# Seven block products instead of eight for token chunks 2 and 3 of the gate/up stage

**Profiler page.** One profiled execution on the slowest core, in us unless ns is written; L12 is line 12 of the kernel. 1 busy time (PEld: TensorE's weight loads), 2 busy tenths in 40 slices (PEclk: granted clock), 3 DMA queues, 4 the chain that ended last, 5 costly groups with the idle time before them and its releaser, 6 DMA issues.

```text
span 983.6 us, 14029 instructions
## 1 busy us (share of the span) xinstructions
PE 956.6 (97%) x4696; PEld 460.1 (47%) x4696; DVE 772.9 (79%) x1445; ACT 581.7 (59%) x852; POOL 99.4 (10%) x132
## 2 busy tenths in 40 slices
PE   6999999999999999999999999999999979999997
PEld 5566565644444444444444444444444434444443
DVE  7869676567888888888888888888888679888865
ACT  4543435576666666666666666666666556655542
POOL 0039960000000000000000000000000000000000
PEclk8999999999999999999999999999999989999999
DMA  6120200120111111111111111111131864444421
GB/s 259 50 86 1 86 0 22 43 86 2 66 65 64 64 64 45 61 64 64 64 64 64 64 43 46 61 64 64 64 123 70 340 248 152 151 150 149 149 96 45
DMA packets 18311, 85.15 MB, mean 87 GB/s; under 512 B 2272, under 2 KB 3552, under 8 KB 12512
## 3 DMA queue, kind: packets, MB, share of 16 engines
q1 hardware_dynamic: 18272, 84.62, 23.7%
HBM read 65.21 MB, written 18.35 MB: 85 GB/s over the span
## 4 chain that ended last, share of the span: by engine, by line
PE 81%; DVE 11%; ACT 5%; issue 2%; DMA 1%; DVEq 0%; SPq 0%; ACTq 0%
PE ps L680 42%; PE ps L853 15%; PE ps L828 4%; PE ps L511 2%; PE ps L559 2%; PE ps L515 2%; PE ps L513 2%; PE ps L538 2%; DVE gu_in L1012 2%; ACT gu_w L1508 2%; DVE work L1205 1%; PE ps L524 1%; PE ps L528 1%; PE ps L526 1%; ACT work L1586 1%
## 5 line engine op out<-in xcount | busy, mean ns | idle before, releaser
L680 PE MATMUL ps<-xn,gu_w 128*128 128x512 f16 x1680 | 378.4, 379 | 2.1 <-DVE work L1217 1.6
L680 PEld LDWEIGHTS ps<-xn,gu_w 128*128 128x128 f16 x1680 | 162.9, 98 | 203.8 <-DVE work L1217 10.6
L1586 ACT ACTIVATE work<-work 128x512 f32<-128x512 f32 (+1 forms) x88 | 55.4, 629 | 121.7 <-DVE work L1235 98.8
L1205 DVE SCALAR_TENSOR_TENSOR work<-work 128x512 f16<-128x512 f32 (+1 forms) x120 | 83.1, 692 | 4.1
L680 PE MATMUL ps<-xn,gu_s 128*128 128x512 f16 x336 | 79.4, 379 | 0.0
L680 PE MATMUL ps<-tx,gu_s 128*128 128x512 f16 x336 | 76.1, 379 | 0.4 <-DVE work L1212 0.4
L1198 DVE TENSOR_SCALAR work<-work 128x512 f32<-128x512 f32 (+1 forms) x120 | 50.8, 423 | 28.6 <-ACT work L1586 27.3
L1586 ACT ACTIVATE work<-ps,descale 128x512 f32<-128x512 f32 x32 | 21.9, 685 | 71.3 <-PE ps L828 70.5
L853 PE MATMUL ps<-xn,tx 128*128 128x512 f16 x256 | 61.9, 386 | 0.0
L853 PE MATMUL ps<-xn,gu_in 128*128 128x512 f16 x256 | 60.5, 379 | 0.0
L1513 ACT ACTIVATE gu_w<-gu_in,to_unit_n 128x1024 f16<-128x1024 f32 x42 | 48.2, 1148 | 17.0 <-DVE gu_in L1012 17.0
(11 more groups left out here) (185 smaller groups left out, 1659.9 us busy)
## 6 DMA issues: line engine op xcount, KB each, us to landing
gu_in<-w_gu SPq DMA_DIRECT2D x21, 1024.0 KB, 4.8
down_in<-w_down SPq DMA_DIRECT2D x7, 1408.0 KB, 7.2
spill<-act_q SPq DMA_DIRECT2D x19, 512.0 KB, 2.6
xn<-spill SPq DMA_DIRECT2D x4, 2048.0 KB, 11.4
tx<-x_feat SPq DMA_DIRECT2D x8, 1024.0 KB, 5.6
gu_in<-x_tok SPq DMA_DIRECT2D x8, 512.0 KB, 4.0
gu_w<-x_tok SPq DMA_DIRECT2D x8, 512.0 KB, 6.5
out<-tx SPq DMA_DIRECT2D x16, 256.0 KB, 2.9
```

What stands on the lines that cost most here:

```text
L680: mm = nc.tensor.matmul(ps[:, bank, :], w[k], x[k][part], start=(start and k == 0 and part == 0), stop=(k == HK - 1 and part == 1), skip_g ...
L1205: nc.vector.scalar_tensor_tensor(sgn[r, buf, :], tmp[r], ONES_DOWN, sgn[r, buf, :], ALU.subtract, ALU.mult).then_inc(signed_ok, 1)
L1586: nc.scalar.activation(mag[r, buf, :], src, ACT.Abs, scale=scale).then_inc(mag_ok, 1)
```

**Old kernel.**

| | before |
|---|---|
| time, median of 3 runs | 983.41 us (982.73 to 984.63) |
| the profiled execution's own time | 985.41 us |
| its span | 983.6 us |
| PE busy | 956.6 us, 97%, 4696 matmuls and transposes |
| DVE busy | 772.9 us, 79% |
| ACT busy | 581.7 us, 59% |
| POOL busy | 99.4 us, 10% |
| chain of waits that ended last | PE 81%, DVE 11%, ACT 5% |
| of it L680, the gate/up matmuls | 42% |

**Reference program.**

```python
xn = _layernorm(x, axis=-1)
x = x + attn(xn, Wqkv, bqkv, Wo, bo) + ffn(xn, w_gate, w_up, w_down)

# attn
qkv = jnp.einsum('bsc,cf->bsf', x, Wqkv) + bqkv
attn = softmax((q @ k.T) * d ** -0.5)
return (attn @ v) @ Wo + bo

# ffn
xf = x.astype(jnp.float32) / 128.0
gate = jnp.einsum('bsh,ih->bsi', xf, w_gate)
up = jnp.einsum('bsh,ih->bsi', xf, w_up)
inter = jax.nn.silu(gate) * up
inter_q = jnp.trunc(jnp.clip(inter * 128.0, -128.0, 127.0)).astype(jnp.int8)
down = jnp.einsum('bsi,hi->bsh', inter_q.astype(jnp.float32), w_down)
return jnp.trunc(jnp.clip(down * 128.0, -128.0, 127.0)).astype(jnp.int8)
```

**Change tried.** Unit 1 of each gate/up tile uses the seven block products too. Its token sums are made once, into `tx[:, 1]`: three by GpSimd, in 104 instructions on 256 columns (`more_token_sums`), and one by VectorE over half of `xn[:, 3]`, in 20 instructions on 512 columns within the first full tile (`other_sum`), between VectorE's other work. GpSimd does them once all four chunks are normalised, between its reductions for the first tiles. The QKV weight parts, which lay in `tx[:, 1]`, are put into the down weights' buffer, the second half of `gu_s` and a part of `attn_t` that is still unused. TensorE, VectorE and ScalarE get the waits for the sums. At the end of the gate/up stage one projection stands ahead of the last tile's `up_1_second`. In the down stage the load of the third tile's weights is issued after three stores of the first tile, not before them.

```diff
-        down_in = sb("down_in", [P, DN + DT * P], F32)
+        spare = sb("spare", [P, DN + DT * P + CH], F32)
+        down_in = spare[:, 0:DN + DT * P]
+        t1_work = spare[:, DN + DT * P:DN + DT * P + CH].rearrange("p (r s) -> p r s", r=2)
...
-        wqkv_hi = sums1[:, 0:NF * GU].rearrange("p (f k c) -> p f k c", f=NF, k=KT)
-        wqkv_lo = sums1[:, NF * GU:2 * NF * GU].rearrange("p (f k c) -> p f k c", f=NF, k=KT)
+
+
+
+        in_spare = spare[:, 0:6 * GU // 2].bitcast(F16).rearrange("p (f k c) -> p f k c", f=6, k=KT)
+        in_sums = gu_s[:, 1, :, :, :].rearrange("p a k c -> p (a k c)").rearrange("p (f k c) -> p f k c", f=2, k=KT)
+        v_hi, v_lo = in_spare[:, 2:4, :, :], in_spare[:, 4:6, :, :]
+        w_hi = [in_spare[:, 0, :, :], in_spare[:, 1, :, :], in_sums[:, 0, :, :], in_sums[:, 1, :, :],
+                in_spare[:, 2, :, :], in_spare[:, 3, :, :]]
+        w_lo = [attn_t[:, f // 2, f % 2, 2 * CH:4 * CH].rearrange("p (k c) -> p k c", k=KT) for f in range(2 * DT)]
+        w_lo += [in_spare[:, 4, :, :], in_spare[:, 5, :, :]]
...
+        T1_STEPS = T_STEPS + 26 * HK
...
-                if first:
-                    load_down(h + 2)
-                store(h, par, [0])
-                if not first:
-                    load_down(h + 2)
-                store(h, par, range(1, B))
+                store(h, par, range(B - 1 if first else 1))
+                load_down(h + 2)
+                store(h, par, range(B - 1 if first else 1, B))
...
+            def more_token_sums(k):
+
+                for e in range(2):
+                    base = T_STEPS + 26 * k + 13 * e
+                    cols = slice(e * CH // 2, (e + 1) * CH // 2)
+
+                    def x(c, part, kt):
+                        return xn[:, c, part, kt, cols]
+
+                    def t(i, part):
+                        return tx[:, 1, i, part, k, cols]
+
+                    w0, w1 = t1_work[:, 0, :], t1_work[:, 1, :]
+                    nc.gpsimd.tensor_tensor(w0, x(2, 0, k), x(2, 1, k), ALU.add).then_inc(t_step, 1)
+                    nc.gpsimd.tensor_tensor(w1, x(3, 0, k), x(3, 1, k), ALU.add).then_inc(t_step, 1)
+                    pool.wait_ge(t_step, base + 2)
+                    nc.gpsimd.tensor_tensor(w1, w1, w0, ALU.subtract).then_inc(t_step, 1)
+                    pool.wait_ge(t_step, base + 3)
+                    nc.gpsimd.tensor_tensor(w0, x(3, 0, HK + k), x(3, 1, HK + k), ALU.add).then_inc(t_step, 1)
+                    nc.gpsimd.tensor_copy(t(0, 0), w1).then_inc(t_step, 1)
+                    pool.wait_ge(t_step, base + 4)
+                    nc.gpsimd.tensor_tensor(w0, w0, w1, ALU.subtract).then_inc(t_step, 1)
+                    pool.wait_ge(t_step, base + 5)
+                    nc.gpsimd.tensor_tensor(t(0, 1), w1, t(0, 0), ALU.subtract).then_inc(t_step, 1)
+                    pool.wait_ge(t_step, base + 6)
+                    nc.gpsimd.tensor_copy(t(1, 0), w0).then_inc(t_step, 1)
+                    pool.wait_ge(t_step, base + 8)
+                    nc.gpsimd.tensor_tensor(w1, x(2, 0, HK + k), x(2, 1, HK + k), ALU.add).then_inc(t_step, 1)
+                    nc.gpsimd.tensor_tensor(t(1, 1), w0, t(1, 0), ALU.subtract).then_inc(t_step, 1)
+                    pool.wait_ge(t_step, base + 9)
+                    nc.gpsimd.tensor_tensor(w1, w1, w0, ALU.subtract).then_inc(t_step, 1)
+                    pool.wait_ge(t_step, base + 11)
+                    nc.gpsimd.tensor_copy(t(2, 0), w1).then_inc(t_step, 1)
+                    pool.wait_ge(t_step, base + 12)
+                    nc.gpsimd.tensor_tensor(t(2, 1), w1, t(2, 0), ALU.subtract).then_inc(t_step, 1)
+                    pool.wait_ge(t_step, base + 13)
+
             pool.wait_ge(xhi_ok, 2 * TT)
             pool.wait_ge(xlo_ok, 2 * TT)
             for k in range(HK):
                 token_sums(k)
-            for n in range(IT + HT):
+            reduce_max(QKV, 1)
+            pool.wait_ge(xhi_ok, B * TT)
+            pool.wait_ge(xlo_ok, B * TT)
+            more_token_sums(0)
+            low_parts(0, 0)
+            reduce_max(1 + QKV, 0)
+            more_token_sums(1)
+            low_parts(1, 1)
+            more_token_sums(2)
+            more_token_sums(3)
+            for n in range(2, IT + HT):
...
-            SUMS = (True, False)
+            SUMS = (True, True)
...
-                    if isinstance(n, int):
-                        pe.wait_ge(t_step, T_STEPS)
+                if isinstance(n, int):
+                    pe.wait_ge(t_step, T1_STEPS if p else T_STEPS)
 
                 def low():
                     with pe.If_ne(tile_low[par], 0):
                         if SUMS[p]:
-                            if isinstance(n, int):
+                            if isinstance(n, int) and p == 0:
                                 pe.wait_ge(t3_ok, 16)
+                            elif isinstance(n, int):
+                                pe.wait_ge(t3_step, 5 * HK)
...
             gate_up(1, 1, first=True)
+            pe.wait_ge(t3_step, 5 * HK)
...
-            up_1_second(NI, 1, 1)
             pe.wait_ge(inter_ok, B * NI)
             project(1, 0)
+            up_1_second(NI, 1, 1)
...
+            def other_sum(k):
+
+                w0, w1 = sig1[:, 1, :], part5[:, 1, :]
+                dve.wait_ge(t_step, T_STEPS + 26 * k + 15)
+                if k > 0:
+                    dve.wait_ge(t3_step, 5 * k)
+                nc.vector.tensor_tensor(w0, xn[:, 3, 0, k, :], xn[:, 3, 0, HK + k, :], ALU.subtract).then_inc(t3_step, 1)
+                nc.vector.tensor_tensor(w1, xn[:, 3, 1, k, :], xn[:, 3, 1, HK + k, :], ALU.subtract).then_inc(t3_step, 1)
+                dve.wait_ge(t3_step, 5 * k + 2)
+                nc.vector.tensor_tensor(w0, w0, w1, ALU.add).then_inc(t3_step, 1)
+                dve.wait_ge(t3_step, 5 * k + 3)
+                nc.vector.tensor_copy(xn[:, 3, 0, k, :], w0).then_inc(t3_step, 1)
+                dve.wait_ge(t3_step, 5 * k + 4)
+                nc.vector.tensor_tensor(xn[:, 3, 1, k, :], w0, xn[:, 3, 0, k, :], ALU.subtract).then_inc(t3_step, 1)
+
             def first_half(n, par, before, prepare):
 
                 if before is not None:
                     gate_1(*before)
+                else:
+
+                    dve.wait_ge(t3_ok, 16)
+                    dve.wait_ge(gu_ready, B)
+                    other_sum(0)
                 gate_0(n, 0, par)
                 if before is not None:
                     up_1(*before)
                     inter_1(*before)
+                else:
+                    other_sum(1)
                 if prepare:
                     gu_max(n + 1, 1 - par)
                 else:
@@ -1278,6 +1359,8 @@
                 if before is not None:
                     quantise_1(*before)
                     inter_0(*before)
+                else:
+                    other_sum(2)
...
-            def second_half(n, par, prepare):
+            def second_half(n, par, prepare, first):
...
+                if first:
+                    other_sum(3)
...
+                if isinstance(n, int) and n == 1 and p == 1:
+
+                    act.wait_ge(t3_step, 5 * HK)
...
+                else:
+                    act.wait_ge(t3_ok, 16)
+                    act.wait_ge(t3_step, 5 * HK)
```

More of the change, by code:

```diff
@@ L254, in build @@
         t_step, t3_ok, s_step, off_ok = sem("t_step"), sem("t3_ok"), sem("s_step"), sem("off_ok")
+        t3_step = sem("t3_step")
         part2_ready, part2_ok, part5_ready, part5_ok, part3_ready, part3_ok = (
@@ L491, in first_queries_keys @@
                     for k in range(KT):
-                        nc.tensor.matmul(ps[:, 4 + f, :], wqkv_hi[:, f, k, :], xpart(0, 0, k, 0, CH),
+                        nc.tensor.matmul(ps[:, 4 + f, :], w_hi[f][:, k, :], xpart(0, 0, k, 0, CH),
                                          start=(k == 0), stop=False)
@@ L495, in first_queries_keys @@
                     for k in range(KT):
-                        nc.tensor.matmul(ps[:, 4 + f, :], wqkv_lo[:, f, k, :], xpart(0, 0, k, 0, CH),
+                        nc.tensor.matmul(ps[:, 4 + f, :], w_lo[f][:, k, :], xpart(0, 0, k, 0, CH),
                                          start=False, stop=False)
@@ L500, in first_queries_keys @@
                     for k in range(KT):
-                        mm = nc.tensor.matmul(ps[:, 4 + f, :], wqkv_hi[:, f, k, :], xpart(0, 1, k, 0, CH),
+                        mm = nc.tensor.matmul(ps[:, 4 + f, :], w_hi[f][:, k, :], xpart(0, 1, k, 0, CH),
                                               start=False, stop=(k == KT - 1))
@@ L510, in queries_keys @@
                     for k in range(KT):
-                        nc.tensor.matmul(ps[:, f, :], wqkv_hi[:, f, k, :], xpart(b, 0, k, 0, CH),
+                        nc.tensor.matmul(ps[:, f, :], w_hi[f][:, k, :], xpart(b, 0, k, 0, CH),
                                          start=(k == 0), stop=False)
```

(20 more changed lines are left out.)

**Forecast.** TensorE was taken to bound the gate/up stage. From 983.4 us, 36.3 us of matmuls came off and 9 us at the start, 3 us in steady tiles and 2 us in the down stage went on: 961 us, range 952 to 972.

**Outcome.** Run time went up by 3.8%.

The change made the kernel slower: 1021.66 us (1020.08 to 1023.06, 4 runs) against 984.02 us (982.73 to 985.1) for the kernel before on the same chip, a ratio of 1.0383 with a 95% interval of 1.0361 to 1.0405.

What follows compares the result with a forecast made beforehand.

Steps and rivals of the forecast that it cites:

- Matmuls removed: Gate/up tiles: 8 matmuls fewer in each of 21 tiles, 168 in all, take 36.3 us off; a tile shrinks to 24.2 us.
- GpSimd's sums "just fit": Start: GpSimd's 104 instructions last some 65 us and end near 235 to 240 us; the first tile wants them at about 242.
- The start at 9 us: First tile: VectorE's 20 own instructions, about 12 us, stand ahead of adds that release TensorE, which waits an estimated 9 us.
- VectorE keeps up "nearly", 3 us lost: Steady gate/up tiles: VectorE's 21.6 us of work per 24.2 us tile loses 0.1 to 0.2 us per tile, 3 us in all.
- The late load of the third down tile, 2 us: Down stage: the third tile's load waits for three results and VectorE sits through it, costing 2 us.
- The way to the slower side that was named: Gate/up tiles: VectorE's fixed order needs 26.3 us per tile, the stage gains nothing, 1001 us; chance of slower 0.05.

**Why the time went up, and where the prediction failed.**

**The main cause: GpSimd's changeovers put the scales of tile 2 off.** VectorE scales a tile's weights by their maximum, which GpSimd reduces over the partitions. The change interleaves GpSimd's new element-wise sums with these reductions. Each change from one kind to the other costs it 5.9 to 7.5 us in which it does nothing, 39.8 us for the six of them, and the sums take 75.9 us. Scales that were there at 234 us before came at 284 us; VectorE stood still for 24.4 us and TensorE for 27.5 us behind it. With those reductions replaced by plain copies, and all the sums kept, the kernel took 991.2 us, not 1021.7, and TensorE's wait of 27.5 us shrank to 0.6 us. With the changeovers kept and the sums cut to 16 columns each, which left 34.4 us of them, it took 980.8 us, with gaps as long as ever and the scales only 2.1 us late for VectorE. So neither alone holds the scales back by much, both together do, and the saving of 30.5 us is what the changeovers cost beside the full sums.

**Matmuls removed: right.** The forecast took 168 matmuls of 0.216 us, 36.3 us, off the path. Their spacing stayed 0.216 us, and where nothing else bound, with VectorE's maximum halved, a tile took 24.2 to 24.4 us as foreseen.

**GpSimd's sums "just fit": this step failed, and it is most of the miss.** The forecast counted from about 160 us, let the sums last some 65 us and end at 235 to 240 us, in time for the first tile; that leaves 10 to 15 us for the reductions. The sums ended at 278 us. They took 75.9 us, 11 us more than forecast, and the rest 42 us: the first sum started at 174.4 us, behind the half tile's reduction (done at 167.3 us) and a changeover of 7.1 us, and the four changeovers around the reductions between the sums (three of them, in two places, where the forecast named two) took 26.8 us. The trace before did not show the price: GpSimd changed from one kind to the other twice in it, inside waits of 31.02 and 28.05 us for VectorE. The forecast also looked at the wrong consumer. It asked when TensorE wants the sums, about 242 us, and not when VectorE wants the reduction that stands behind them in GpSimd's order: it read that at 233.7 us before, and was ready to at 239.8 us in the run with short sums. The forecast was 961 us, the measured time 1021.7 us. Some 44 us of the difference lie ahead of the second full tile (53.3 us lost, 9 forecast), 9 us in tiles 2 to 21 (11.9 lost, 3 forecast) and 6 us in the down stage (8.0 lost, 2 forecast). The changeovers alone do not explain the direction: without them the kernel was still 0.7% slower than the kernel before.

What GpSimd does in a gap, no run shows. The Trainium skill, "GPSIMD Engine Reference", section 2.1, states that the first call to a freshly loaded GpSimd kernel costs about 6 us that no instruction in the profile shows. The gaps here have that size, 5.9 to 7.6 us, and no instruction in them; that a kernel is loaded anew at each change of kind is an inference, which the page does not state and no run tested.

**The start at 9 us: far too small.** These 9 us were forecast for TensorE's waits behind VectorE's 20 extra instructions, and nothing for GpSimd. Up to the second full tile the kernel lost 51.6 us, or 53.3 us against a first tile shortened by its 1.7 us. 28.7 us of it went with the changeovers. With the sums cut to 16 columns the second tile still started 10.7 us late (257.3 us against 246.6), with waits of 3.6, 3.1 and 3.3 us in the first tile. About 2.1 us of them go back to VectorE's wait for the scales; the others lie in the span of VectorE's extra instructions, so the forecast of that part was close to right. The rest lies with the sums' own length. While GpSimd works on them, VectorE's instructions get longer: the same 512-column subtraction took up to 1.21 us beside the full sums, 0.69 us behind them, and 0.69 us beside the sums on 16 columns. TensorE's clock fell too: TensorE stood idle from 258.3 to 285.8 us, and over 267 to 294 us its clock was granted at 0.54 of full speed, so mostly at the lower of its two levels (1.2 and 2.4 GHz). Behind the wait of 9.4 us 12 matmuls took 4.59 us, where 12 took 2.75 us before. No run tells how much of the time each of the two cost. The Trainium skill, "SBUF — State Buffer", section "Who interferes with whom", states that a VectorE instruction with two inputs in SBUF contends with a GpSimd instruction that reads SBUF, because its second input comes through a read interface that the two share. The trace agrees: the subtraction has two such inputs, and a GpSimd instruction of the sums that took 0.67 us while VectorE stood idle (at 265.73) took 1.11 us while VectorE worked (at 244.58).

**VectorE keeps up "nearly", 3 us lost: right mechanism, size off by four.** Tiles 2 to 21 gained 22.7 us where 160 matmuls are 34.6 us, so 11.9 us were given back. VectorE's order needs 25.0 us a tile, because its 21.6 us of work come with waits for ScalarE and gaps between instructions; at 24.2 us of matmuls it is the bound. With 1.1 us a tile taken from its work the time fell by 12.4 us.

**The late load of the third down tile, 2 us: too small.** The load was issued after three stores, VectorE waited 7.3 us for it, and the down stage grew by 8.0 us. With the load put back alone the kernel took 1013.2 us, 8.4 us less.

**The way to the slower side that was named was the wrong one.** It was VectorE as the bound of every tile, at 26.3 us. VectorE did become the bound, at 25.0 us, and the stage still gained. The loss came ahead of it, in one tile. With all three causes taken away together the kernel took 969.0 us, 1.5% under the kernel before, so the removed matmuls are worth time once the rest is out of their way. That is not yet a complete kernel: two of the three edits leave out work that the result needs, the reductions of the first scales and half of each maximum, and no run shows how much of the gain is left with that work in place.

**What to carry to other kernels.**

Work that is free by an engine's busy share is not free by its order: look for what stands behind it in that engine's queue, and when the next engine wants that. Price each change between element-wise work and reductions over partitions on GpSimd at the 5.9 to 7.6 us measured here. Keeping the two in separate blocks should save most of it, which no run here tried. When the bound engine is relieved, add up the next engine's chain for one period with its waits, not its busy time.

**What the runs showed of the hardware.**

GpSimd's changeover from element-wise work to reductions over partitions, or back, costs 5.9 to 7.6 us in either direction and does not depend on the size of the instructions around it (0.2 or 0.67 us). Two reductions in a row have no such gap. In the kernel before it was hidden in waits for other engines, so that only a trace with both kinds close together shows it, as idle time put down to "issue". Beside GpSimd's sums on 256 columns, VectorE's 512-column subtraction on SBUF took up to 1.21 us in place of 0.69 us; beside the same sums on 16 columns it took 0.69 us.
